# Two-layer graph network: nodes of each tile permuted by residue mod 4, conv1 units in a new order, y updated in contiguous rows

## What was changed

The nodes of a tile are stored by residue mod 4: place 32 r + w holds node 4 w + r. The host lays out x, adjT and out so, and y updates go over rows of 32 contiguous elements. The group outputs are computed transposed (features on partitions, the bias as an extra row of the product), summed in fusedT, transposed back (fuse) and added to tile 0. x is loaded in five parts, the taps in three parts of each parity, in another layout. Every unit of transposes uses the two pT banks, every unit of conv1 the two pH banks. The group products stay in their order, with the units between them.

```diff
-        PHASES = [((0,), range(4, 8)), ((1,), range(4, 8)), ((0, 1), range(1, 4)), ((0, 1), range(0, 1))]
+        PHASES = [((0,), range(4, 8)), ((1,), range(4, 8)), ((0,), range(1, 4)), ((1,), range(1, 4)), ((0, 1), range(0, 1))]
...
                 sp.dma_start(x0T[:], t["l0_xT"]).then_inc(ld, 16)
+                load_w1(0)
+                sp.dma_start(small[:], t["l0_small"]).then_inc(gl, 16)
+                load_w1(1)
+                load_w1(2)
                 load_x(0)
+                load_w1(3)
+                load_w1(4)
...
+                load_w2(0)
+                load_x(1)
+                load_w2(1)
+                load_w2(2)
+                load_x(2)
+                load_x(3)
+                load_w2(3)
+                load_w2(4)
+                load_x(4)
+                for i in (0, 2, 1):
+                    sp.dma_start(even[:, i], t["conv2_w"][:, 0, i]).then_inc(wl[i], 16)
+                    sp.dma_start(odd[:, i], t["conv2_w"][:, 1, i]).then_inc(wl[i], 16)
...
-                for b in range(B):
-                    ins = nc.tensor.matmul(bank_of("O", k)[0:GP, b * D:(b + 1) * D], nadjT[:, k, b * GP:(b + 1) * GP],
-                                           sup2[:, k, :], start=True, stop=True)
+                for c in range(DC):
+                    ins = nc.tensor.matmul(bank_of("O", k)[:, c * GR:(c + 1) * GR], sup2[:, k, c * P:(c + 1) * P],
+                                           nadjT[:, k, :], start=True, stop=True)
...
+                def fuse(k):
+                    pe.wait_ge(fr_g, NG - 1)
+                    bank_free("F", k)
+                    for b in range(B):
+                        for c in range(DC):
+                            ins = nc.tensor.transpose(bank_of("F", k)[:, b * D + c * P:b * D + (c + 1) * P],
+                                                      fusedT[:, c, b, :], ident[:, :])
...
                 def y_part(co, p, odd):
-                    return y[:, co, :, :].rearrange("p b (w r) -> p b w r", r=4)[:, :, :, 2 * odd + p]
+                    return y[:, co, :, :].rearrange("p b (k r w) -> p (b k) r w", r=4, w=WR)[:, :, 2 * odd + p, :]
+
+                def by_tile(x):
+                    return x.rearrange("p (q w) -> p q w", w=WR)
...
-                                view, bank.rearrange("p (b w) -> p b w", b=B),
+                                view, by_tile(bank),
...
                 norm(0)
                 bn_coefficients()
...
+                norm(1)
+                low_x(0)
+                v.wait_ge(x_ld[2], 16)
+                norm(2)
+                add_out(1)
                 low_x(1)
+                add_out(2)
+                v.wait_ge(x_ld[3], 16)
+                norm(3)
+                low_x(2)
+                add_out(3)
+                add_out(4)
+                v.wait_ge(fm, 1)
+                v.wait_ge(x_ld[4], 16)
+                nc.vector.tensor_tensor(x1[:, :, 0, :], x1[:, :, 0, :], bank_of("F", 0)[:, :].rearrange("p (b d) -> p b d", b=B),
+                                        ALU.add).then_inc(fadd, 1)
                 v.wait_ge(fadd, 1)
-                norm(3)
-
-                v.wait_ge(wl, 32 * DC)
-                v.wait_ge(gm, len(ACT_FILLS))
+                norm(4)
+                low_x(3)
+                v.wait_ge(wl[0], 32)
                 nc.vector.tensor_tensor(taps(1, 0), taps(0, 0), taps(2, 0), ALU.add).then_inc(gs0, 1)
-                low_x(2)
-                low_x(3)
                 v.wait_ge(gs0, 1)
...
+                project(0)
+                project(1)
+                transpose_adj(0)
+                for k in range(2, NG):
+                    project(k)
+                hidden(0)
+                hidden(1)
+                support(0)
+                transposes(0)
+                hidden(2)
+                support(1)
+                group_out(0)
+                hidden(3)
                 conv1(0)
+                support(2)
+                group_out(1)
+                hidden(4)
+                transposes(1)
+                support(3)
+                group_out(2)
                 conv1(1)
                 transposes(2)
+                support(4)
+                group_out(3)
+                group_out(4)
+                conv1(2)
+                fuse(0)
                 transposes(3)
-                conv1(2)
+                conv1(3)
                 transposes(4)
                 conv1(4)
```

More of the change, by code:

```diff
@@ L33 @@
 NPAIR = (TAPS + 1) // 2
+NL = DC * 3
+WR = P // 4
 PQ = (N + 2 * PAD) // 4
@@ L139, in whole_program @@
         w1 = g.sb("w1", [P, NG, DC, DH])
-        w2 = [(g if k == 0 else w2_place).sb(f"w2_{k}", [P, HC, D])[:, :, :] for k in range(NG)]
+        w2_places = [g, g, g, *[Region(nc, pair_place.end - 4 * DC * B * N + i * 4 * NL * D, 4 * NL * D) for i in (1, 2)]]
+        w2 = [place.sb(f"w2_{k}", [P, HC, D])[:, :, :] for k, place in enumerate(w2_places)]
         x0T = g.sb("x0T", [P, DC, GR])
-        small = g.sb("small", [GR, 2 * NG * GR + GR + 2 * NG])
+        small = g.sb("small", [GR, 2 * NG * GR + GR])
         gmask, geye = [small[:, k * NG * GR:(k + 1) * NG * GR].rearrange("p (g n) -> p g n", g=NG) for k in range(2)]
-        adj0, member, fw = [small[:, 2 * NG * GR + a:2 * NG * GR + b] for a, b in (
-            (0, GR), (GR, GR + NG), (GR + NG, GR + 2 * NG))]
+        adj0 = small[:, 2 * NG * GR:2 * NG * GR + GR]
+        fw_all = g.sb("fw", [P, NG])
+        fw = fw_all[:, :]
         b1 = g.sb("b1", [P, NG, HC])
-        b2 = g.sb("b2", [GP, NG, D])
         A = g.sb("A", [GR, NG, GR])
-        nadjT = g.sb("nadjT", [GR, NG, GR])
+        nadjT = g.sb("nadjT", [GR + 1, NG, GR])
+        sup1 = g.sb("sup1", [GR, NG, DH])
         deg, deg0, dsafe, dpow, dhave, dinv, ghalf = [g.sb(n, [GR, NG]) for n in (
             "deg", "deg0", "dsafe", "dpow", "dhave", "dinv", "ghalf")]
-        wmax, wsum, wrec = [g.sb(n, [GR, 1]) for n in ("wmax", "wsum", "wrec")]
-        wexp, wsm, wmem = [g.sb(n, [GR, NG]) for n in ("wexp", "wsm", "wmem")]
-        sup1 = g.sb("sup1", [GR, NG, DH])
+        wmax, wsum, wrec = [g.sb(n, [P, 1]) for n in ("wmax", "wsum", "wrec")]
+        wexp, wsm = [g.sb(n, [P, NG]) for n in ("wexp", "wsm")]
         hT = Region(nc, f.taps.end + 3 * 4 * DC * 3 * D, 4 * DC * 3 * D).sb("hT", [P, NG, HC, GR])
[L156 to L159, removed]
+        sup2 = Region(nc, f.taps.end + 2 * 4 * DC * 3 * D, 4 * DC * 3 * D).sb("sup2", [GR + 1, NG, D])
+        act2 = g.sb("act2", [P, 2, DC * GR])
+        fusedT = g.sb("fusedT", [P, DC, B, P])
         w1_place = Region(nc, f.taps.end + 4 * DC * 3 * D, 4 * DC * 3 * D)
@@ L183, in whole_program @@
         il = m.sem("ident_loaded")
-        x_ld = [m.sem(f"x_loaded{k}") for k in range(4)]
+        x_ld = [m.sem(f"x_loaded{k}") for k in range(5)]
         cl = m.sem("conv_constants_loaded")
@@ L188, in whole_program @@
         b1l = m.sem("b1_loaded")
-        b2l = m.sem("b2_loaded")
-        wl = m.sem("taps_loaded")
+        b2l = m.sem("group_rows_loaded")
+        wl = [m.sem(f"taps_loaded{k}") for k in range(3)]
         x_st = m.sem("x1_stored")
@@ L193, in whole_program @@
         pads = m.sem("pads_zeroed")
+        fz = m.sem("fused_zeroed")
         dve = m.sem("dve_chain")
@@ L199, in whole_program @@
         wm = m.sem("fusion_max")
+        sm = m.sem("fusion_weights_ready")
         we = m.sem("fusion_exp")
@@ L283, in tap_source @@
             return taps(c, {0: 0, 3: 2, 1: 2 if n < 4 else 0, 2: 1}[j]), j in (1, 2)
-        FILLS = [(w[0], int(w[1])) for w in "U0 U1 T0 U2 U3 U4 H0 H1 S0 H2 S1 O0 H3 S2 O1 H4 S3 O2 S4 O3 O4".split()]
+        FILLS = [(w[0], int(w[1])) for w in "U0 U1 T0 U2 U3 U4 H0 H1 S0 H2 S1 O0 H3 S2 O1 H4 S3 O2 S4 O3 O4 F0".split()]
         ACT_FILLS = [w for w in FILLS if w[0] in "UHS"]
@@ L291, in bank_of, with by_node, by_place @@
             return pY[FILLS.index((step, k)) % 4]
[L293 to L297, removed]
+        def by_node(x):
+            return x.rearrange("p (q w r) -> p q w r", q=DC * B, r=4)
+        def by_place():
+            return fusedT[:].rearrange("p c b (r w) -> p (c b) w r", r=4)[:, :, 0:GP // 4, :]
         def all_groups(x):
@@ L309, in load_x, with load_w2, load_w1 @@
                 def load_x(e):
-                    q, nh = e % 2, 1 - e // 2
-                    sp.dma_start(x1[:, q, 4 * nh:4 * nh + 4, :], t["x"][q][:, 4 * nh:4 * nh + 4, :]).then_inc(x_ld[e], 16)
+                    bs, ks = PHASES[e]
+                    bs, ks = slice(bs[0], bs[-1] + 1), slice(ks[0], ks[-1] + 1)
+                    sp.dma_start(x1[:, bs, ks, :], t["x"][:, bs, ks, :]).then_inc(x_ld[e], 16)
+                def load_w2(k):
+                    sp.dma_start(w2[k], t["l0_w2"][:, k]).then_inc(w2l[k], 16)
+                def load_w1(k):
+                    sp.dma_start(w1[:, k], t["l0_w1"][:, k]).then_inc(w1l[k], 16)
                 sp.dma_start(x0T[:], t["l0_xT"]).then_inc(ld, 16)
[L314 to L317, removed]
```

(125 more changed lines are left out.)

80 lines of the change are left out of this document (27 added, 53 removed).

## The computation

```python
GROUPS = [range(25), [0..8], [0, 9..14], [6, 7, 8, 12, 13, 14], [3, 4, 5, 9, 10, 11]]
# layer 0: only nodes 0..24 of the 1024 are touched
for g, idx in enumerate(GROUPS):
    h = relu(norm_adj(adj[idx, idx]) @ (x[idx] @ W1[g]) + b1[g])      # 256 -> 512
    o = relu(norm_adj(adj[idx, idx]) @ (h @ W2[g]) + b2[g])           # 512 -> 256
    fused[idx] += softmax(fusion_w)[g] * o
x = layernorm(x + fused)                                              # (16, 1024, 256)
# layer 1
h = relu(bn1(conv1(xT)))                     # 1x1, 256 -> 256
x_conv = relu(bn2(conv2(h)) + xT)            # 17 taps along the nodes, pad 8
s = x @ w_se.T + b_se
A = exp(-dist(s, s))
x_nmp = A @ relu(x @ w_msg.T + b_msg)        # 1024 x 1024 per element
out = GRU([x_conv, x_nmp], x)
x = layernorm(x + out)
```

## Baseline

| | before |
| --- | --- |
| measured, median of 3 (us) | 378.93 (378.44 to 381.69) |
| profiled execution: time, span of its slowest core (us) | 378.04, 376.2 |
| granted clock of the cores | 0.958 to 0.976 |
| PE, VectorE, ScalarE busy | 89%, 77%, 41% |
| PE idle 50 to 60, 60 to 70, 80 to 90 us | 2.2, 3.7, 5.3 us |
| granted clock 40 to 50, 50 to 60 us | 1.00, 0.66 |

### One profiled run, no edit

One profiled execution on the slowest core, in us unless ns is written; L12 is line 12 of the kernel. 1 busy time (PEld: TensorE's weight loads), 2 busy tenths in 40 slices (PEclk: granted clock), 3 DMA queues, 4 the chain that ended last, 5 costly groups with the idle time before them and its releaser, 6 DMA issues.

```text
span 376.2 us, 4510 instructions; the slowest of 8 cores (367.6 to 376.2 us)
## 1 busy us (share of the span) xinstructions
PE 335.5 (89%) x1565; PEld 260.8 (69%) x1565; DVE 289.5 (77%) x523; ACT 155.3 (41%) x257; POOL 37.0 (10%) x59
## 2 busy tenths in 40 slices
PE   3989966985999998999796999998999979989992
PEld 1356655864888876658664787786888858868882
DVE  1417847899887988899999776778758777886875
ACT  1357756154436233363375534635232443231211
POOL 1122000000022101400000000000000000000342
PEclk9989978898999998999899999999899999999997
DMA  7999960000157905506456412103221231100110
GB/s 201 268 300 303 287 239 2 0 0 0 30 84 118 189 2 84 84 2 184 151 158 178 139 32 83 56 2 95 77 68 53 75 84 57 30 28 28 44 44 28
DMA packets 23311, 36.52 MB, mean 97 GB/s; under 512 B 2328, under 2 KB 15128, under 8 KB 23288
## 3 DMA queue, kind: packets, MB, share of 16 engines
q1 hardware_dynamic: 19144, 30.65, 26.8%
q0 software_dynamic: 3856, 5.51, 9.2%
q10 hardware_dynamic: 288, 0.08, 0.1%
HBM read 26.79 MB, written 4.19 MB: 82 GB/s over the span
## 4 chain that ended last, share of the span: by engine, by line
PE 40%; DVE 34%; issue 11%; ACT 9%; DMA 4%; SPq 1%; POOL 1%; DVEq 0%; POOLq 0%; ACTq 0%
PE f_pY L83 23%; PE f_pT L83 6%; DVE Dlo L632 4%; DMA w<-in_l_w 4%; PE f_pH L83 3%; PE f_pY L925 3%; DVE Alo L1469 3%; ACT whi L401 2%; DVE y L718 2%; DVE y L733 2%; ACT Dhi L466 2%; DVE wlo L660 2%; ACT E L1326 2%; DVE rz L1491 1%; PE f_pY L934 1%
## 5 line engine op out<-in xcount | busy, mean ns | idle before, releaser
L83 PE MATMUL f_pY<-Dhi,whi 128*128 128x512 f32 x140 | 58.2, 415 | 10.8 <-DVE wlo L657 5.3
L83 PE MATMUL f_pY<-Dlo,whi 128*128 128x512 f32 x140 | 57.1, 408 | 0.0
L83 PE MATMUL f_pY<-Dhi,wlo 128*128 128x512 f32 x140 | 56.8, 406 | 0.0
L83 PEld LDWEIGHTS f_pY<-Dhi,whi 128*128 128x128 f32 x140 | 27.6, 197 | 19.1 <-DVE wlo L657 6.5
L466 ACT CAST Dhi<-Dt 128x1036 fp32r<-128x1036 f32 x18 | 18.2, 1056 | 50.8 <-DVE Dt L689 21.8
L1463 DVE TENSOR_TENSOR E<-E,adj 128x512 f32<-128x512 f32 x32 | 22.0, 688 | 21.2 <-ACT E L1326 21.2
L83 PEld LDWEIGHTS f_pY<-Dhi,wlo 128*128 128x128 f32 x140 | 27.6, 197 | 6.9
L83 PEld LDWEIGHTS f_pY<-Dlo,whi 128*128 128x128 f32 x140 | 27.7, 198 | 6.4
L1362 ACT ACTIVATE th<-rz 128x512 f32<-128x512 f32 x16 | 10.1, 633 | 52.1 <-DVE rz L1491 52.1
L83 PE MATMUL f_pY<-Ahi,msgh 128*128 128x512 f32 x64 | 26.4, 413 | 5.5 <-DVE Alo L1469 5.3
L632 DVE TENSOR_TENSOR Dlo<-Dt,Dhi 128x1036 fp32r<-128x1036 f32 x18 | 21.4, 1233 | 6.7 <-ACT Dhi L466 6.7
(11 more groups left out here) (236 smaller groups left out, 816.5 us busy)
## 6 DMA issues: line engine op xcount, KB each, us to landing
adj<-in_adjT SPq DMA_DIRECT2D x32, 256.0 KB, 2.9
w<-in_l_w SPq DMA_DIRECT2D x10, 512.0 KB, 12.1
even<-in_conv_w SPq DMA_DIRECT2D x2, 1152.0 KB, 20.5
x<-in_x SPq DMA_DIRECT2D x4, 512.0 KB, 19.3
odd<-in_conv_w SPq DMA_DIRECT2D x2, 1024.0 KB, 20.8
y<-xlo POOLq DMA_DIRECT2D x4, 512.0 KB, 7.0
n_x<-x_scratch SPq DMA_DIRECT2D x16, 128.0 KB, 2.4
out<-outt SPq DMA_DIRECT2D x16, 128.0 KB, 2.0
```

The source lines that it names most:

```text
L83: last = nc.tensor.matmul(out, a, b, start=start and k == 0, stop=stop and k == len(steps) - 1)
```

## Timing with the edit

The kernel needs nearly the same time, 0.5% more.

The changed kernel takes 380.45 us (median), the kernel before 378.7 us; the ratio is 1.005 with a 95% interval of 1.003 to 1.007. The forecast was 367.5 us. The profiled execution's slowest core has a span of 376.5 us, against 376.2 us before. That execution took 378.29 us, the shortest of the 21, so its trace may understate the loss.

What follows compares the result with a forecast made beforehand. It took the pipeline before conv2, held by the wait for taps, and a nearly full VectorE from 110 to 206 us as bounds: 378.9 - 7 - 4.5 gives about 367.5 us, with 8 chances in 10 for 362 to 373.5 us.

Steps and rivals of the forecast that it cites:

- conv2 starts about 7 us earlier, near 58 us: Stage before the first conv2 matmul (old start 64.87 us): sum of early gains less charges, about 7 us earlier.
- The lower clock: conv1 matmuls after the idle time, 0.32 us apart in place of 0.18, were to give back 1 to 2 us.
- Transposes and conv1 now share two banks each: Early stage: each unit waits for the one before; charged 1 to 2 us together with tile 0 coming last.
- the longer path of tile 0: Early stage: tile 0 comes last behind fuse, norm and scale; within the same charge of 1 to 2 us.
- The 3.64 us: PE's idle time ahead of a conv1 unit before conv2, blamed on VectorE waiting for all taps; expected to go.
- a third of the time: Five output products of 1.05 us on PE, with 64 moving columns for 256: about 3.5 us less, fuse transposes taking 0.5 us.
- I count 4 to 5 us: y updates at 110 to 206 us: contiguous rows save 9 us of VectorE over 20 updates, counted lower for PE's small idle time.
- taken as fixed: Everything outside the early stage and the y updates was to shift unchanged.
- The strongest way to a slower time: Shared banks and tile 0's path delay conv2 4 us past its old start, rows save nothing: 383 us; slower by over 1%: 0.03.

## Afterwards

### Why the prediction was wrong

The main cause of the unchanged time (380.45 us against 378.7 us, where 367.5 us was forecast): from the first conv2 matmul on, the change saves about 8 us with updates of y over rows of 32 contiguous elements, and the new order of the work before conv2 costs about 10 us. With the rows of y alone, put into the kernel before, it took 371.0 us against 378.9 us; the changed kernel with the group products put back ahead of the units took 369.9 us against 380.45 us. A unit is a set of tiles that goes through the transposes, the split in high and low parts and conv1 together; there are five.

- **"conv2 starts about 7 us earlier, near 58 us": this step failed.** It started at 73.1 us on the slowest core, 8.3 us later than before. I added up what the change removes (the wait for the taps, shorter products, the clock) and charged 1 to 2 us for the new dependencies in one lump. I never walked through the new order on each engine. It puts the units' transposes and conv1 between the group products, and TensorE stood still there for a unit's operand while products of other groups could run: with the first unit's transposes behind three group products that don't need them, its wait of 2.43 us was gone. The changed kernel waits 2.43 us for the first scaled tiles, 1.93 us for the third unit's high and low parts, which ScalarE makes only after the last groups' outputs, then 2.44 and 1.43 us for the fourth and fifth unit. The Trainium skill, page "PSUM — Partial Sum Buffer", section "Engine vs sequencer instructions", says that matmuls start and complete in program order and that the queues of ScalarE and VectorE are strictly first in, first out; these waits agree with it.
- **The gains of that sum hardly came either.** With the old order of group products and units, and all the rest of the change kept, the kernel took 369.9 us, 1.1 us less than the kernel before with the rows of y alone, and the intervals of the two ratios overlap. The first conv2 matmul came at 62.7 us on the slowest core, 2.1 us earlier than before and not 7, and in the median of the cores 1.1 us later. Waits of 1.2 to 1.4 us remain ahead of each of the last three units. In the kernel before, the transposes of the fourth and fifth unit stood ahead of conv1 of the unit in front of each; whether the waits come from the new place of these, right before the unit's own conv1, no run shows.
- **The lower clock, which I booked as a gain, became a loss.** On six of eight cores the wait of 2.43 us was followed by a stretch at the lower clock, in which the eight matmuls of the second group's support took 3.67 us (3.46 to 3.67 on these cores) in place of 1.94 us. On the slowest core conv1 of the third and fourth unit ran at the lower clock as well, 3.7 and 3.6 us in place of 2.2 us each with the old order: the very matmuls 0.32 us apart that I had expected to be rid of. Of the 10.4 us by which conv2 begins later on that core than with the old order, 6.2 us are work at the lower clock and 4.0 us are waits. These are the slowest core's rows, 25 to 30 and 30 to 35 us (busy time of PE, granted clock, DMA):

```profile
25.00:30.00 5.00, 2.93 (x16) 0.77 1.03 374
30.00:35.00 5.00, 5.00 (x16) 0.55 0.92 259
```

  With the first unit's transposes moved behind three group products the kernel took 374.4 us, and with ScalarE's high parts of the third unit moved ahead of its reads of the last groups as well 371.5 us. By these medians two places in the order are worth 8.9 us, and by the interval of the second run 4 to 12 us.
- **"Transposes and conv1 now share two banks each" and the longer path of tile 0, charged with 1 to 2 us: not the main cost.** On the slowest core of the changed kernel the low halves of the last three units ended at 54.6, 62.0 and 67.6 us and their conv1 began at 54.7, 62.1 and 67.7 us, while the shared banks of conv1 had been read by 49.9, 59.3 and 66.6 us: none of them held TensorE up. Without the addition of the fused outputs to tile 0, conv2 began only 0.5 us earlier in the median, and the kernel took 377.8 us, so the wait for them is worth 2.6 us by the medians. With the old order back and the shared banks and tile 0 alone and last kept, the kernel took 369.9 us.
- **"The 3.64 us" of waiting for the taps "go": the wait for the taps is gone, but it was worth less.** VectorE waited 2.70 us for the taps on core 2, the slowest core and the only one I had read. Cores 2, 4 and 6 waited 3.55 to 3.69 us at that place of TensorE and began conv2 at 64.0 to 64.9 us. Cores 1, 3, 5 and 7 waited 0.9 us and began at 58.6 to 59.5 us, core 0 waited 1.8 us and began at 61.6 us. So 0.9 us of the 3.64 us weren't the taps. The time is the slowest core's, so the term counts, but with this wait gone on the three cores, core 0 would still begin at 61.6 us, 3.3 us earlier than core 2 did.
- **The output products "a third of the time": mis-sized.** They went from 1.05 to 0.66 us, so five of them save 2 us and not 3.5 us.
- **"I count 4 to 5 us" for the rows of y: right in mechanism, too small.** An update went from 1.13 to 0.74 us (I had taken 0.68 us), so 20 of them save 7.8 us of VectorE and not 9. From the first conv2 matmul to the end the median core needs 6.4 us less, and the time of the kernel before fell by 7.9 us with that part alone. I had capped the gain at PE's idle time between 120 and 200 us, 6.7 us, and taken two thirds of it. That was no cap: from the first conv2 matmul to the first graph product PE had idled 10.2 us. On the slowest cores that stretch went from 127.1 to 122.0 us, 5.1 us, which is near my range. The part behind it, which I had taken as fixed, went from 184.2 to 181.4 us. Some 1.8 us of this are the clock and not the rows: before, the three cores with a clock of 0.94 from 250 to 280 us took 184.1 to 184.3 us there and the five with 1.00 took 182.2 to 182.4 us; after, all eight had 1.00.
- The strongest way to a slower time that I named, an early stage stretched by shared banks and the path of tile 0 to 4 us past the old start of conv2 and rows that save nothing, had half of the outcome: the stage did stretch, by 8 us, but for the order and the clock; the rows did save.

### What to carry to other kernels

When a change reorders work on engines that take it in order, write the new order of all engines side by side and ask at each place whether the operand is there, before adding up what is saved: here two ill-placed steps cost about 9 us. Price the clock behind a wait as well as the wait: on the slowest core the work at the lower clock cost 6.2 us and the waits 4.0 us. Split the span at an event of the program (here the first conv2 matmul) and not at fixed times; two terms of 8 us that cancel look like no change otherwise. Read the stage on all cores, since the slowest one may wait where the others don't.

### What the runs showed of the hardware

- A VectorE update of 128x512 float32 with a step of four elements (16 bytes) in one SBUF operand and in the output took 1.13 us; with rows of 32 contiguous elements it took 0.74 us, both with a bank of PSUM and with SBUF as the other input. The Trainium skill, page "SBUF — State Buffer", section "Door 1: The DMA port swizzle", says that SBUF has lines of 16 bytes, that at least two accesses to a line are wanted, and also that float32 may step by four elements for free. With a step of 16 bytes each element lies in a line of its own. The measurement differs from the free step: it cost 0.39 us per update.
- A gap of about 2.4 us on TensorE was followed by the lower clock on six cores and not on two (clock 1.00 on cores 2 and 4 from 20 to 40 us), in the same execution of the same program. The cores that kept the clock began conv2 at 65.0 and 66.3 us, the six others at 70.2 to 73.1 us; the two had also begun the first support product 0.9 to 3.1 us earlier than the others.
- From the first conv2 matmul to the first graph product the kernel before needed 126.7 to 127.4 us on its cores, and with the contiguous rows 121.8 to 122.1 us on every core of the changed kernel, of the one with these rows alone and of the one with the old order, at mean clocks of 0.94 to 0.97: the clock hardly moved this stretch, in which VectorE was busy 110 to 116 us.
